# Both ends of a fused cross-attention and mixture-of-experts program rearranged: set-up inside tile 0, another load order, the last weight products and biases moved, Sqrt and reciprocal in the expert tail

## What was changed

The set-up matmuls (router, gate, key bias) are issued within tile 0's attention and write another PSUM bank; stage 0 has no units any more, stages 1 to 7 have 12 each (9 or 10 before), stage 8 has 16 as before, stage 9 has 28 (32 before). The loads come in another order, b1 is loaded as columns (broadcast as an operand) where a zero-padded 1 MB array was loaded, and three biases likewise. The bias sums of the sixth expert move to stage 8, those of the seventh into stage 9; both and the eighth write bank TB. b2 is added on 32 rows with a factor 1/32 in place of one row. Of the bias matmuls of the expert tail two stand ahead of it, the rest between the experts. The scatter of tile 6 comes one stage earlier. In the tail, GpSimd's (variance + eps)^-0.5 becomes ScalarE's Sqrt and VectorE's reciprocal, the token indices are kept as integers in the slots, and VectorE's order is changed.

The core of the diff (allocations, semaphores, host arrays and same-shape moves of a bank are left out):

```diff
-K_G1, K_BQ, K_WG, K_BV, K_BO, K_BE1, K_END = 0, 2, 10, 26, 282, 538, 794
+K_G1, K_BQ, K_WG, K_BV, K_BO, K_BE1, K_DIAG, K_END = 0, 2, 10, 26, 28, 30, 32, 34
...
-UNITS = [(8, 8, 0), (2, 5, 2), (2, 5, 2), (2, 5, 2), (2, 3, 4), (2, 5, 2), (3, 5, 2), (2, 5, 2), (0, 12, 4), (9, 7, 16)]
...
+UNITS = [(0, 0, 0), (2, 8, 2)] + [(2, 8, 2)] * 6 + [(2, 10, 4), (8, 4, 16)]
...
             sp.wait_ge(s_xf[0], 16)
+            sp.dma_start(wn_sb, wnat).then_inc(s_wn, 16)
+            sp.dma_start(win_sb[:, :, 0:3 * D], win).then_inc(s_win, 16)
             sp.dma_start(x_ft[:, 1], x_fm[:, 1]).then_inc(s_xf[1], 16)
             sp.dma_start(x_sb[:, 1], x_tok[:, 1]).then_inc(s_xt[1], 16)
-            sp.dma_start(ring[:, 0].rearrange("p w t d -> p (w t d)"), w12in[0]).then_inc(s_w[0], 16)
-            sp.dma_start(k_sb, cols).then_inc(s_k, 16)
-            sp.dma_start(win_sb[:, :, 0:3 * D], win).then_inc(s_win, 16)
-            sp.dma_start(wn_sb, wnat).then_inc(s_wn, 16)
             sp.dma_start(wo_sb[:, :, 0:D], wo).then_inc(s_wo, 16)
             sp.dma_start(rows[:, :, :].rearrange("p r d -> p (r d)"), rows_in.partition_broadcast(P)).then_inc(s_rows, 16)
-            sp.dma_start(b1pad.rearrange("p t e m -> p (t e m)"), b1p).then_inc(s_b1, 16)
+            sp.wait_ge(s_win, 16)
+            sp.dma_start(ring[:, 0].rearrange("p w t d -> p (w t d)"), w12in[0]).then_inc(s_w[0], 16)
+            sp.dma_start(b1c[:, :, :].rearrange("p t e -> p (t e)"), b1t).then_inc(s_b1, 16)
+            sp.wait_ge(s_zb, 1)
+            sp.dma_start(b12p[0:32, :, :].rearrange("p e d -> p (e d)"), b2.partition_broadcast(32)).then_inc(s_b2, 16)
+            sp.wait_ge(s_rows, 16)
             sp.dma_start(ring[:, 1].rearrange("p w t d -> p (w t d)"), w12in[1]).then_inc(s_w[1], 16)
+            sp.wait_ge(s_w[0], 16)
             sp.dma_start(x_ft[:, 2:NJ], x_fm[:, 2:NJ]).then_inc(s_xf[2], 16)
             sp.dma_start(x_sb[:, 2:NJ], x_tok[:, 2:NJ]).then_inc(s_xt[2], 16)
-            sp.wait_ge(s_zb, 1)
-            sp.dma_start(b12p[0:1, :, :].rearrange("p e d -> p (e d)"), b2).then_inc(s_b2, 16)
             sp.wait_ge(s_zero, 1)
+            sp.wait_ge(s_w[1], 16)
             for e in range(E):
                 sp.dma_start(xdisp[e * CAP:(e + 1) * CAP].rearrange("(p r) d -> p (r d)", p=P), zero).then_inc(s_zd, 16)
...
-            pool.memset(zero, 0.0).then_inc(s_zero, 1)
+            pool.memset(zero, 0.0).then_inc(s_zz, 1)
+            pool.wait_ge(s_zz, 1)
+            pool.memset(disp_i[:, T - 2:T, TOK], NTOK).then_inc(s_zero, 1)
...
-                if 3 <= k < NJ + 2:
+                if 3 <= k < NJ + 1:
...
-                if k >= 3:
-                    if k < NJ + 2:
+                if 3 <= k < NJ + 1 or k == NJ + 2:
+                    if k < NJ + 1:
                         pool.wait_ge(s_y1, k - 1)
                     without_expert(k - 3)
...
+                if NJ <= k < NJ + 2:
+                    scatter(k - 2)
                 if k == NJ + 1:
-                    scatter(k - 2)
+                    without_expert(k - 3)
...
-            rstd("z", 0)
-            rstd("z", 1)
             for e in range(E):
-                if e + 2 < E:
-                    rstd("z", e + 2)
                 pool.wait_ge(s_zo, e + 1)
                 if e == 0:
                     pool.wait_ge(s_bst, 16 * NJ)
                 for s in range(2):
                     c = (e * 2 + s) * D
-                    pool.indirect_dma_start(out=out_rows, out_offset=bass.IndirectOffsetOnAxis(ap=toki[:, e, s:s + 1], axis=0),
...
-            for e in range(E + 3):
-                if e < E:
-                    act.wait_ge(s_xeTp, e + 1)
-                    copy(xeT[:, e % 4].rearrange("p c n -> p (c n)"), xeT_banks[e % 3][:, :], s_xeT)
-                if e >= 3:
-                    z_norm(e - 3)
+            def xeT_copy(e):
+                act.wait_ge(s_xeTp, e + 1)
+                copy(xeT[:, e % 4].rearrange("p c n -> p (c n)"), xeT_banks[e % 3][:, :], s_xeT)
+
+            def z_deviation(e):
+                act.wait_ge(s_var["z"], e + 1)
+                act.activation(sdz[:, e, :], mvz[:, e, :, 1], ACT.Sqrt, bias=epst[:, 0:1]).then_inc(s_sd, 1)
+
+            act.wait_ge(s_eps, 2)
+            act.activation(nmr[:, 0, :], mhalf[:, :], ACT.Sqrt, bias=epst[:, 0:1], scale=-1.0).then_inc(s_sd, 1)
+            for e in range(3):
+                xeT_copy(e)
+            for e in range(E):
+                z_deviation(e)
+                if e + 3 < E:
+                    xeT_copy(e + 3)
+                z_norm(e)
...
-            stats_x(0)
+                dve.tensor_tensor(b12p[:, e, :], PP[:, 1, 0:D] if e < E - 3 else TB[:, 0:D], b12p[:, e, :], ALU.add).then_inc(s_b12, 1)
+
             dve.wait_ge(s_wm, 1)
             dve.tensor_tensor(wc[:, :, :], wx_sb[:, :, :], QB[:, 0:D].unsqueeze(1).broadcast_to([P, 2, D]), ALU.subtract).then_inc(s_wc, 1)
-            dve.wait_ge(s_diag, 16)
+            dve.wait_ge(s_k, 16)
             dve.wait_ge(s_x2p, 1)
             for c in range(2):
-                last = dve.tensor_scalar(x2n[:, c, :], KV[:, c * L * S2:(c + 1) * L * S2], 0.0, diag_sb[:, c:c + 1], ALU.max, ALU.mult)
+                last = dve.tensor_scalar(x2n[:, c, :], KV[:, c * L * S2:(c + 1) * L * S2], 0.0, k_sb[:, K_DIAG + c:K_DIAG + c + 1], ALU.max, ALU.mult)
             last.then_inc(s_x2n, 1)
+            stats_x(0)
...
-            def setup_late():
+            dve.wait_ge(s_k, 16)
+            for c in range(2):
+                last = dve.tensor_scalar(g1wg[:, c, :], k_sb[:, K_WG + c * E:K_WG + (c + 1) * E], k_sb[:, K_G1 + c:K_G1 + c + 1], None, ALU.mult)
+            last.then_inc(s_gw, 1)
+            dve.wait_ge(s_cst, 16)
...
+            def inverse_deviation(e):
+                dve.wait_ge(s_sd, e + 2)
+                dve.reciprocal(rsz[:, e, :], sdz[:, e, :]).then_inc(s_rs["z"], 1)
...
             for e in range(E + 2):
                 if e < E:
                     expert_sum(e)
+                if 1 <= e <= E:
+                    inverse_deviation(e - 1)
+                if e < E:
+                    sum_stats(e)
+                if 1 <= e <= E:
+                    minus_mean_rstd(e - 1)
                 if e >= 2:
                     gained(e - 2)
-                if 1 <= e <= E:
-                    minus_mean_rstd(e - 1)
                 if e < E:
-                    sum_stats(e)
+                    sum_variance(e)
                 if e >= 2:
                     expert_out(e - 2)
-                if e < E:
-                    sum_variance(e)
 
         @block.tensor
         def _(pe):
...
+                b = PP[:, 1, 0:D] if e < E - 3 else TB[:, 0:D]
                 for t in range(FT):
                     g = t % 4
-                    last = pe.matmul(PP[32 * g:32 * (g + 1), 1, 0:D], b1pad[:, t, e, :], ring[:, e % 2, 1, t, :], start=(t < 4), stop=(t >= 4),
+                    last = pe.matmul(b[32 * g:32 * (g + 1), :], b1c[:, t, e:e + 1].broadcast_to([P, 32]), ring[:, e % 2, 1, t, :], start=(t < 4), stop=(t >= 4),
                                      tile_position=(0, 32 * g))
                 last.then_inc(s_bp, 1)
...
                 if k == 0:
                     pe.wait_ge(s_cst, 16)
                     pe.wait_ge(s_ctxn, 16)
+                    router_setup()
                 if k < NJ:
                     probs_transposes(k)
                 if 1 <= k <= NJ:
                     key_value_diff(k - 1)
                 if k < NJ:
                     attended(k)
-                finished = gap(k, 0)
+                if k == 0:
+                    wo_gate_setup()
+                gap(k, 0)
                 if k >= 2:
                     router_places(k - 2)
                 if k + 1 < NJ:
                     x1_rep(k + 1)
-                if done_b < finished:
+                finished = gap(k, 1)
+                if 1 <= k <= NJ and done_b < min(finished, E - 3):
                     if k >= 2:
                         pe.wait_ge(s_r, k - 1)
-                    if done_b:
-                        pe.wait_ge(s_b12, done_b)
                     b12_sums(done_b)
                     done_b += 1
-                gap(k, 1)
+                if k == NJ:
+                    pe.wait_ge(s_xres, NJ)
+                    b12_sums(E - 3)
+                if k == NJ + 1:
+                    b12_sums(E - 2)
                 if k == 0:
-                    router_setup()
-                    wo_gate_setup()
                     bias_setup()
                 if 1 <= k <= NJ:
                     o_transposes(k - 1)
                     if done_b:
                         pe.wait_ge(s_b12, done_b)
                     out_projection(k - 1)
-            while done_b < E:
-                pe.wait_ge(s_b12, done_b)
-                b12_sums(done_b)
-                done_b += 1
+            b12_sums(E - 1)
...
             def bias(e):
```

(96 more changed lines are left out.)

25 lines of the change are left out of this document (12 added, 13 removed).

## The program it belongs to

```python
x = x + xattn(layernorm(x), ctx, mask, W, diagonal)      # x: (L=2, N=1024, D=256), ctx: (2, 77, 256)
x = x + ffn(layernorm(x), ...)

def xattn(x1, x2, x2_mask, W, diagonal):
    s = einsum('bih,bjh->bij', relu(x1 @ W.T) * diagonal, relu(x2 @ W.T))
    return softmax(s + (1 - mask) * -10000) @ x2

def ffn(x, ...):
    y1 = ln(x + mha(x, ...), ln1_g, ln1_b)               # 4 heads; attention runs over L = 2
    return ln(y1 + moe(y1, wg, w1, b1, w2, b2), ln2_g, ln2_b)

def moe(x, ...):                                          # 2048 tokens, E=8 experts, FF=1024
    gates = softmax(x @ wg); idx = argmax(gates)          # cap = 256 rows for each expert
    loc = place among the tokens of the same expert; keep = loc < cap
    h = disp @ w1 + b1                                    # no activation between the two
    y = h @ w2 + b2
    return where(keep, gate * y[slot], 0)
```

## Baseline

| | before |
|---|---|
| median of three runs | 254.4 us (251.99 to 255.1) |
| profiled execution, device time | 252.66 us |
| its span, first to last instruction | 250.8 us |
| TensorE busy | 202.5 us (81%), mean granted clock 0.916 |
| VectorE busy | 154.6 us (62%) |
| GpSimd busy | 125.2 us (50%) |
| ScalarE busy | 63.9 us (25%) |
| DMA | 41.12 MB, mean 164 GB/s |

### Profiler output for the unedited kernel

One profiled execution on the slowest core, in us unless ns is written; L12 is line 12 of the kernel. 1 busy time (PEld: TensorE's weight loads), 2 busy tenths in 40 slices (PEclk: granted clock), 3 DMA queues, 4 the chain that ended last, 5 costly groups with the idle time before them and its releaser, 6 DMA issues.

```text
span 250.8 us, 3341 instructions
## 1 busy us (share of the span) xinstructions
PE 202.5 (81%) x1042; PEld 157.5 (63%) x1042; DVE 154.6 (62%) x501; ACT 63.9 (25%) x169; POOL 125.2 (50%) x198
## 2 busy tenths in 40 slices
PE   2769999999998997898998995899955988995000
PEld 2548887686785776776876874768644836873000
DVE  0442032959989899799899899684740012987730
ACT  2010103133342152251332341322211002552310
POOL 1614022223387577476676665672673000388884
PEclk9968959999999999999999998999995999999555
DMA  6999999560002823003804811038186548002101
GB/s 188 373 384 416 425 413 394 185 285 0 0 1 86 292 88 126 3 0 118 341 5 128 332 43 64 0 84 352 49 286 211 175 122 340 4 23 84 58 27 57
DMA packets 11691, 41.12 MB, mean 164 GB/s; under 512 B 1726, under 2 KB 4818, under 8 KB 10265
## 3 DMA queue, kind: packets, MB, share of 16 engines
q1 hardware_dynamic: 9058, 35.45, 38.3%
q0 software_dynamic: 2096, 5.05, 5.3%
q10 hardware_dynamic: 520, 0.42, 0.6%
HBM read 29.64 MB, written 12.62 MB: 168 GB/s over the span
## 4 chain that ended last, share of the span: by engine, by line
PE 56%; DVE 16%; POOL 9%; issue 9%; DMA 6%; ACT 2%; POOLq 1%; SPq 0%; DVEq 0%
PE psW L861 16%; PE psTB L767 6%; PE psP L838 5%; POOL out_x L364 4%; PE psQ L811 4%; PE psKV L831 3%; DMA ring<-in_w12in 3%; PE psP L872 3%; PE psTA L792 3%; PE psTB L786 2%; DVE xres L516 2%; PE psTB L774 2%; DMA x_sb<-in_x_tok 2%; PE psV L819 2%; DVE disp L582 2%
## 5 line engine op out<-in xcount | busy, mean ns | idle before, releaser
L861 PE MATMUL psW<-ring 128*128 128x256 f32 x256 | 65.4, 404 | 5.4 <-DMA ring<-in_w12in 5.4
L861 PEld LDWEIGHTS psW<-ring 128*128 128x128 f32 x256 | 50.6, 203 | 15.8 <-DMA ring<-in_w12in 6.2
L767 PE MATMUL psTB<-arena,wc 128*128 128x256 f32 x64 | 15.7, 388 | 5.6 <-DVE xres L516 4.6
L300 POOL DMA_INDIRECT slot_rows<-disp,slot x16 | 16.3, 1016 | 6.5 <-issue 4.6
L364 POOL DMA_INDIRECT out_x<-disp,toki x16 | 16.5, 1032 | 4.2 <-issue 4.2
L257 POOL TENSOR_TENSOR disp<-xres,rows 128x512 f32<-128x512 f32 x8 | 10.2, 1270 | 14.7 <-DVE o_sb L555 13.4
L811 PE MATMUL psQ<-win_sb,hT 128*128 128x256 f32 x64 | 16.4, 401 | 0.7 <-ACT hT L376 0.7
L767 PEld LDWEIGHTS psTB<-arena,wc 128*128 128x128 f32 x64 | 11.6, 189 | 7.9 <-issue 5.3
L251 POOL TENSOR_TENSOR vareps_z<-mv_z,epst 128x2 f32<-128x2 f32 x8 | 3.5, 432 | 25.7 <-DVE mv_z L725 25.6
L263 POOL TENSOR_TENSOR hb<-h_sb,bo 128x512 f32<-128x512 f32 x8 | 10.1, 1266 | 12.2 <-DVE bo L657 11.6
L838 PE MATMUL psP<-wo_sb,oT 128*128 128x264 f32 x64 | 16.1, 395 | 0.0
(11 more groups left out here) (162 smaller groups left out, 434.6 us busy)
## 6 DMA issues: line engine op xcount, KB each, us to landing
ring<-in_w12in SPq DMA_DIRECT2D x8, 2048.0 KB, 8.1
slot_rows<-disp SPq DMA_DIRECT2D x8, 514.0 KB, 23.2
arena<-slot_rows SPq DMA_DIRECT2D x7, 514.0 KB, 6.1
out_x<-x_sb SPq DMA_DIRECT2D x8, 256.0 KB, 7.9
arena<-in_x_fm SPq DMA_DIRECT2D x1, 1536.0 KB, 20.6
x_sb<-in_x_tok SPq DMA_DIRECT2D x1, 1536.0 KB, 23.4
arena<-in_b1p SPq DMA_DIRECT2D x1, 1024.0 KB, 14.9
win_sb<-in_win SPq DMA_DIRECT2D x1, 768.0 KB, 11.9
```

Of the source, the lines that this page charges most:

```text
L300: pool.indirect_dma_start(out=xdisp, out_offset=bass.IndirectOffsetOnAxis(ap=slot[:, l, j:j + 1], axis=0), in_=disp[:, l * NJ + j, :], in_ ...
L767: last = pe.matmul(TB[:, h * L * P:(h + 1) * L * P], wc[:, c, h * P:(h + 1) * P], x_ft[:, j, c, :], start=(c == 0), stop=(c == 1))
L861: mm = pe.matmul(AC[:, c * D:(c + 1) * D], ring[:, e % 2, 0, t, c * P:(c + 1) * P], ring[:, e % 2, 1, t, :], start=(t == 0), stop=(t == 7))
```

## Measured

Run time went down by 6.0%.

The changed kernel takes 238.77 us (median of 4 runs, 237.59 to 241.34) against 253.45 us for the kernel before (median of 4, 251.99 to 255.1): ratio 0.9404, 95% interval 0.9313 to 0.9494. The trace read here is of that second series, an execution of 236.92 us with a span of 235.2 us.

What follows compares the result with a forecast made beforehand. The prediction took TensorE in the tile loop, with waits at both ends, as the bound; 254.4 - 10 + 4.5 - 10.5 - 5 = 233.4 us, predicted as 233, 8 times in 10 between 226 and 241.

Steps and rivals of the forecast that it cites:

- The front: Up to the first query matmul: units leave, set-up slides into tile 0's waits, query near 27 us, saving 10 us.
- the 254.4 of the sum: Time of the kernel before from which the forecast added its savings and costs, reaching 233.4 us.
- way to the other side: Whole kernel: VectorE delayed 2 to 3 us per tile, loads starving tiles 1 and 2, expert rows pacing; about 255 us.
- The loop: Tiles 0 to 6: twenty more units, 8.6 us of matmuls, half absorbed in idle TensorE, plus 4.5 us.
- The last weights: Behind the loop: earlier sums hide the eighth expert's load, four units fewer remain, biases are shortened; minus 10.5 us.
- The expert tail: Last stretch: without GpSimd's reciprocal root VectorE sets the pace, and the scatter backlog goes; minus 5 us.

Runs made afterwards that it cites:

- that second series: The changed kernel, unedited, run again beside its variants against the kernel before: 238.29 us, ratio 0.9434; the trace is of its execution of 236.92 us.

## Afterwards

### Why the prediction was right, and which of its steps missed

**The main cause.** The program became 15 us faster because of its end: the eighth expert's weights are loaded in time, and the expert tail no longer goes through GpSimd's power instructions. The stretch from the last tile's residual to the first bias matmul of the tail fell from 54.16 to 42.84 us, the tail from 47.43 to 41.19. With only the sixth expert's bias sums put back to where they were, which delays that load by 10 us, the kernel took 245.03 us instead of 238.29 (6.7 us more, 4.8 when the drift between the two series is taken out), and TensorE stood 5.58 us; with only GpSimd's power and the order that belongs to it put back it took 243.01 us. The front and the loop together brought nothing: -6.75 and +8.71 us.

**The total and the direction.** 233 us was forecast, within 226 to 241; about 238.5 came. The front gave 3.2 us less than forecast and the loop cost 4.2 more; the two stretches of the end gave 2.1 us more, and the kernel before measured 1 us less than the 254.4 of the sum. That the total is within 6 us is thus in part errors that cancel.

**The front: the step that failed.** The forecast was that the product units leave stage 0, the set-up hides in tile 0's waits, the query starts near 27 us, and the 10 us are kept. The query started at 24.30 us (37.32 before), earlier than forecast. But the next step on the path was not the query chain: VectorE does tile 2's statistics ahead of tile 1's residual, and the x of tiles 2 to 7 stands behind both first weight loads, as it did in the kernel before. There it landed at 37.3 us, 0.9 us ahead of its use, so the trace of before had a second limit right behind the query, which the forecast did not look at. In the changed kernel it landed at 35.9 us, VectorE stood 9.91 us, and the residual came only 6.75 us earlier than before. With tile 2's two slices loaded ahead of the second expert's weights, and nothing else changed, the residual came at 30.04 us and the kernel took 227.97 us, 10.3 us less. The forecast had named starved loads only as part of its way to the other side, at 5 us for tiles 1 and 2. While x comes late, the empty stage 0 even costs: with sixteen units back in it, and fewer in the loop, the kernel took 235.17 us, 3.1 less than the changed kernel. Sixteen units there together with the early x were not tried. The DMA engines are full in that stretch in both kernels (a share of 0.96 and 0.95 over the whole front, at 370 and 353 GB/s; 407 GB/s in the changed kernel's stall, and 413 GB/s in the variant with the early x, each over stretches of 5 to 8 us), so in it the order of the loads is the schedule. The Trainium skill, "DMA: Bandwidth & Descriptors", section "Where 436 GB/s comes from", puts the port ceiling at 435 GB/s and says that for loads from HBM a limit near 358 binds; the 407 to 413 GB/s of these traces stay below the first and above the second, with one core at work, and the measurement decides.

**The loop: right sign, mis-sized.** Half of the 8.6 us of the twenty units was to vanish in idle time, leaving 4.5. The loop grew by 8.71. Two of these microseconds are TensorE's clock: it stood 6.84 us while VectorE waited, and 26 matmuls after it took 7.43 us at a granted clock of 0.72 (between its two levels, 1.2 and 2.4 GHz) where they take 5.43 us at 1.00 without the stall. The Trainium skill, "TensorE: Matmul & The Clock Gate", section "What's actually happening", says that the array's clock is throttled by default and that activity releases it; the trace agrees, 0.72 behind the stall and 1.00 in the following stretch. The other 6.7 us are the units, and almost nothing of them was absorbed. With the early x, where the loop has no slow clock, it takes 112.10 us against 105.41 in the kernel before, 6.7 more, and holds 34.74 us of the product's matmuls against 27.62, 7.1 more; TensorE's idle time in the loop is 5.94 us there and 6.13 in the kernel before. So the idle time that the forecast counted on, 2.5 us in one tile's window, was left as it was; its own reading of another tile, TensorE busy 16.03 of 16.90 us, was the better guide. Why the added units do not fall into it was not taken apart. Only the three added units of stage 7, which stand behind the last tile's residual, ran in idle time: there TensorE stood 2.83 us in the kernel before, waiting for VectorE (the line below). With two of these three and fourteen others moved back to stage 0, the stretch behind that residual became only 0.08 us shorter, and the wait in it, 0.78 us in the changed kernel, grew to 2.10.

```profile
154.67 1.12 PE L792 MATMUL psTA<-cst,o_sb 128*128 128x128 f32 x4 [2.83 <-DVE o_sb L555]
```

**The last weights: right, with one misread row.** 10.5 us was forecast and 11.32 came; putting the sixth expert's sums back alone cost 8.1 of these. But "TensorE then stands 8.43 us" read the load's share of the chain as idle time. The idle time was 5.37 us, in the timeline of the kernel before:

```profile
190.83 9.33 PE L861 MATMUL psW<-ring 128*128 128x256 f32 x32 [5.37 <-DMA ring<-in_w12in]
```

The same 32 matmuls took 9.33 us behind that wait and 7.10 us at full clock in the changed kernel. In the whole stretch TensorE's idle time fell from 10.60 to 3.14 us: besides the 5.37, the wait of 2.83 us shown above shrank to 0.78, two waits of 0.55 and 0.59 us around the last sums are gone, and one of 1.68 us for VectorE is new. The four units fewer of the last stage, 1.7 us in the forecast, are one unit fewer in this stretch, as the three added to stage 7 stand in it too.

**The expert tail: right.** 5 us was forecast; 6.24 came, of which the normalization alone is 4.7 to 4.9 (kernel time and stretch). GpSimd's 3.95 us for each expert became 3.02. That VectorE now sets this pace is half shown. Two successive experts in the changed kernel (length, busy us of TensorE, its weight loads, VectorE, ScalarE, GpSimd):

```profile
214.71:217.74 3.03, 3.03 (x15) 2.20 (x14) 3.03 (x12) 1.77 (x5) 2.04 (x3) 1.00 0.24 87
217.74:220.80 3.06, 1.70 (x8) 1.15 (x7) 3.06 (x12) 2.10 (x6) 2.07 (x3) 1.00 0.24 86
```

In the first TensorE and VectorE are both busy throughout; in the second TensorE runs out of matmuls, and VectorE alone keeps the 3.06 us. Its work, put at 3.5 us, is 3.03, and TensorE needs as much, so a lighter VectorE alone would gain little there; that was not tried. Of the remaining 1.3 us the likely source is the bias matmuls, two instead of five ahead of the first expert: the first transposes of the tail start 1.92 us after the first bias matmul, 4.53 before. That was not tried by itself.

### What to carry to other kernels

When a start is shortened, look for the next load that the freed engines will ask for: while the DMA engines are full, every byte ahead of that load is time, and two slices of together 0.5 MB in the right place were worth 10.3 us here. The trace of before shows such a load: its landing, 37.3 us, stood 0.9 us ahead of its use. A chain row that names a DMA gives the load's time, not the engine's idle time; read the idle time from the timeline, and add what the clock loses after it. Cut the program at events that every variant has, count in each what the edit adds there (7.1 us of matmuls for 6.7 us of loop here), and make one edit for each stretch: gains and losses that cancel in the total (-6.75 and +8.71 us here) then show.

### What the runs showed of the hardware

- A stall of TensorE costs more than its length: 2.0 us more over the next 26 matmuls after 6.84 us of idle, 1.4 us over 32 matmuls after 5.58 us in the variant with the sixth sums late, 2.2 us over the same 32 after 5.37 us in the kernel before.
- GpSimd's add on 128 x 2 elements takes 0.57 us in the tail with the power restored and its power 0.72 us, beside 1.0 us for issuing one indirect DMA and 0.30 us between two; ScalarE's Sqrt on the same elements takes 0.28 us and VectorE's reciprocal 0.17 us. The change of ScalarE's table ahead of the tail took 1.28 us and the next instruction followed at once, under TensorE's bias matmuls.
- The same list of loads landed tile 2's x at 35.8, 35.9 and 36.5 us in three executions.
